# A sandwich of attention and a routed feed-forward layer: normalising moved to ScalarE, keys left unprojected, third parts shared by GpSimd and VectorE

### What does this kernel compute?

```python
h, s = 16, 16                                   # heads, head size; x is (4, 1024, 256)
x  = _layernorm(x)
xd = (x @ W_down).reshape(b, t, h, s)
keys    = einsum('bthk,hik->bthi', xd, tokeys) * scale
queries = einsum('bthk,hik->bthi', xd, toqueries) * scale
values  = einsum('bthk,hik->bthi', xd, tovalues)
attn = softmax(einsum('bqhs,bkhs->bhqk', queries, keys))
out = einsum('bhqk,bkhs->bqhs', attn, values).reshape(b, t, e) @ W_unify + b_unify
```

### What was edited?

- ScalarE normalises the chunks (scale and bias in one activation); GpSimd computes the bias, the negated mean times the inverse root.
- The two block-diagonal matrices of queries and keys are multiplied once into one, which makes the queries; the down projection itself serves as the keys. The values' matrix is multiplied once into W_unify, and the values are the down projection turned by TensorE. Values go to banks 6 and 7. The load of W_unify moves to the start.
- The queries' rests are subtracted from PSUM, the keys' from the copy in SBUF. The magnitudes are taken from the first parts, in one instruction for a chunk; in the last chunk in four, ahead of the bound, with three of its four subtractions behind the bound and one within it.
- Third parts: one instruction of VectorE for the queries, one of GpSimd for the keys.
- The stores of batch 1 are issued ahead of the first row loads, no longer behind them.

```diff
             store_parts(0)
+            store_parts(1)
             for c in range(CHUNKS):
                 sp.wait_ge(parts_stored[c], 16 * 2 * PARTS)
             row_loads(sp, 0, 0, rows_loaded[0], False)
-            with sp.Fori(1, B) as b:
+            with sp.Fori(2, B) as b:
                 store_parts(b)
...
+                pool.wait_ge(m_ready, 2 * U * (i + 1))
+                split = parts[c][:, PARTS:2 * PARTS, :, :].rearrange("p r u t -> p r (u t)")
+                pool.tensor_tensor(split[:, 2], rest[:, U:2 * U, :].rearrange("p u t -> p (u t)"), split[:, 1],
+                                   ALU.subtract).then_inc(k_rest_ready, 1)
...
-            more_constants()
             pool.wait_ge(v_copied, U * B * CHUNKS)
...
             for g in range(GROUPS):
                 values(0, g, True)
+            more_constants()
...
+            act.dma_start(wu[:, :, :], W_unify.rearrange("(u p) e -> p u e", p=P)).then_inc(w_attn, 16)
+
+            def normalise(b, c):
+                j = CHUNKS * b + c
+                if not isinstance(j, int) or j >= CHUNKS:
+                    act.wait_ge(t_done, U * (j - 1))
+                    act.sem_inc(held, 1)
+                act.wait_ge(shift_x_ready, j + 1)
+                for t in range(CT):
+                    k = CT * c + t
+                    ins = act.activation(xn[:, c % 2, t, :],
+                                         xall[:, bass.ds(TILES * b + k, 1), :].rearrange("p n e -> p (n e)"),
+                                         ACT.Identity, bias=shift_x[:, k:k + 1], scale=ln_x.rstd[:, k:k + 1])
+                ins.then_inc(xn_ready, 1)
...
             def chunk(b, c, first, last):
                 i = CHUNKS * b + c
+                if not first:
+                    act.wait_ge(rest_ready, 2 * U * (i - 1))
+                    act.sem_inc(held, 1)
                 for u in range(U):
                     act.wait_ge(wd_done, U * i + u + 1)
-                    act.copy(xdT[:, u, :], bank(2 + u)).then_inc(xdT_copied, 1)
+                    act.copy(xdT[:, c, u, :], bank(2 + u)).then_inc(xdT_copied, 1)
...
                     act.wait_ge(parts_stored[c], 16 * 2 * PARTS * b)
+                    act.wait_ge(h_taken, i - 1)
+                    act.sem_inc(held, 1)
                 for k in range(2 * U):
-                    act.wait_ge(qk_done, 2 * U * i + k + 1)
-                    act.copy(parts[c][:, (k // U) * PARTS, k % U, :], bank(4 + k)).then_inc(h_ready, 1)
+                    if k < U:
+                        act.wait_ge(q_done, U * i + k + 1)
+                    act.copy(parts[c][:, (k // U) * PARTS, k % U, :], bank(4 + k if k < U else k)).then_inc(h_ready, 1)
                 for u in range(U):
                     act.wait_ge(v_done, U * i + u + 1)
                     act.sem_inc(held, 1)
                     act.copy(vall[:, bass.ds(U * b + u, 1), c * CHUNK:(c + 1) * CHUNK].rearrange("p n t -> p (n t)"),
-                             bank(2 + u)).then_inc(v_copied, 1)
+                             bank(6 + u)).then_inc(v_copied, 1)
+                if not last:
+                    act.sem_inc(held, 1)
+                    normalise(b + 1, c)
...
-                for k in range(2 * U):
+                for k in ks:
                     w, u = divmod(k, U)
                     dve.wait_ge(h_ready, 2 * U * i + k + 1)
-                    dve.tensor_tensor(rest[:, k, :], bank(4 + k), parts[c][:, w * PARTS, u, :], ALU.subtract)
-                    dve.tensor_reduce(amax[:, bass.ds(CHUNKS * b + c, 1), k:k + 1].rearrange("p n k -> p (n k)"),
-                                      bank(4 + k), X, ALU.max,
-                                      apply_absolute_value=True).then_inc(rest_ready, 1)
+                    whole = bank(4 + u) if w == 0 else xdT[:, c, u, :]
+                    dve.tensor_tensor(rest[:, k, :], whole, parts[c][:, w * PARTS, u, :],
+                                      ALU.subtract).then_inc(rest_ready, 1)
+
+            def magnitudes(b, c):
+
+                dve.tensor_reduce(amax[:, bass.ds(CHUNKS * b + c, 1), :].rearrange("p n (w u) -> p (n w) u", w=2),
+                                  parts[c].rearrange("p (w r) u t -> p w r u t", w=2)[:, :, 0], X, ALU.max,
+                                  apply_absolute_value=True).then_inc(h_taken, 1)
...
             def last_parts(b, c):
 
                 i = CHUNKS * b + c
-                for k in range(2 * U):
-                    w, u = divmod(k, U)
-                    dve.wait_ge(m_ready, 2 * U * i + k + 1)
-                    dve.tensor_tensor(parts[c][:, w * PARTS + 2, u, :], rest[:, k, :],
-                                      parts[c][:, w * PARTS + 1, u, :], ALU.subtract).then_inc(l_ready, 1)
+                dve.wait_ge(m_ready, 2 * U * i + U)
+                split = parts[c].rearrange("p (w r) u t -> p w r (u t)", w=2)
+                dve.tensor_tensor(split[:, 0, 2], rest[:, 0:U, :].rearrange("p u t -> p (u t)"), split[:, 0, 1],
+                                  ALU.subtract).then_inc(l_ready, 1)
...
                 if last and c == CHUNKS - 1:
+                    last_magnitudes()
                     score_bound()
+                    first_rests(b, c, first, range(1, 2 * U))
+                else:
+                    first_rests(b, c, first)
+                    magnitudes(b, c)
                 last_parts(b, c)
...
-                    pe.wait_ge(rest_ready, 2 * U * i)
+                    pe.wait_ge(rest_ready, 2 * U * i - U)
                 pe.wait_ge(xdT_copied, U * (i + 1))
-                for k in range(2 * U):
-                    pe.matmul(bank(4 + k), bd[:, k, :], xdT[:, k % U, :], start=True, stop=True).then_inc(qk_done, 1)
+                for u in range(U):
+                    pe.matmul(bank(4 + u), bd[:, u, :], xdT[:, c, u, :], start=True, stop=True).then_inc(q_done, 1)
 
                 for u in range(U):
                     for t in range(CT):
-                        ins = pe.matmul(bank(2 + u)[:, t * P:(t + 1) * P], xdT[:, u, t * P:(t + 1) * P],
-                                        bd[:, 2 * U + u, :], start=True, stop=True)
+                        ins = pe.transpose(bank(6 + u)[:, t * P:(t + 1) * P], xdT[:, c, u, t * P:(t + 1) * P],
+                                           ident[:, :])
                     ins.then_inc(v_done, 1)
...
                     if first:
+                        pe.wait_ge(rest_ready, 2 * U * B * CHUNKS - U)
                         pe.wait_ge(ends_ready, GROUPS)
```

More of the change, by code:

```diff
@@ L77, in build @@
         tokn = sb("tokn", [P, 3 * U, P // S, S])
-        bd = sb("bd", [P, 3 * U, P])
+        bd = sb("bd", [P, U, P])
+        wvu = sb("wvu", [P, U, E])
         spread = sb("spread", [P, PP * P], BF16)
-        wu = sb("wu", [P, U, E])
         bu = sb("bu", [P, 1, E])
@@ L112, in build @@
         ln_x, ln_y, ln_r, ln_t, ln_v = (Norm(k) for k in ("ln_x", "ln_y", "ln_r", "ln_t", "ln_v"))
+        shift_x = sb("shift_x", [P, TILES])
         shift_y = sb("shift_y", [P, B, TILES])
@@ L142, in build @@
         xnT = part([P, U, CHUNK])
-        xdT = part([P, U, CHUNK])
+        wu = part([P, U, E], start=REGION // 2)
+        xdT = part([P, 2, U, CHUNK], start=REGION - 4 * CT * E - 2 * U * CHUNK)
         qrows = [part([P, JH, T], BF16, start=0 if g == 0 else None) for g in range(GROUPS)]
@@ L195, in build @@
         shift_zeroed = sem("shift_zeroed")
-        bdT_done = sem("bdT_done")
+        bd_done = sem("bd_done")
         bd_ready = sem("bd_ready")
         held = sem("held")
+        shift_x_ready = sem("shift_x_ready")
+        h_taken = sem("h_taken")
+        k_rest_ready = sem("k_rest_ready")
+        h_partly = sem("h_partly")
         xn_ready = sem("xn_ready")
@@ L203, in build @@
         xdT_copied = sem("xdT_copied")
-        qk_done = sem("qk_done")
+        q_done = sem("q_done")
         h_ready = sem("h_ready")
@@ L267, in build @@
         BLOCKS_MADE, ZEROS_MADE, ALL_MADE = 5, 7, 23
-        W_ATTN = 1 + 3 * U
-        W_FFN_COUNT = 3 + U + 2 + 3 + 2 + 2 + 2 + 2
+        W_ATTN = 2 + 3 * U
+        W_FFN_COUNT = 2 + U + 2 + 3 + 2 + 2 + 2 + 2
         LEVELS = 3
@@ L313, in store_parts @@
                 for c in range(CHUNKS):
-                    sp.wait_ge(l_ready, 2 * U * (CHUNKS * b + c + 1))
+                    sp.wait_ge(l_ready, CHUNKS * b + c + 1)
+                    sp.wait_ge(k_rest_ready, CHUNKS * b + c + 1)
                     for w in range(2):
@@ L350, in _, with across @@
             safe_or(sp, row_maxima)
-            def vec(v, n):
+            def across(v, n):
                 return v.rearrange("(a n) -> a n", a=1).broadcast_to([n, v.shape[0]])
             def small_weights():
-                sp.dma_start(wu[:, :, :], W_unify.rearrange("(u p) e -> p u e", p=P)).then_inc(w_ffn, 16)
                 sp.dma_start(mixk[:, :, :], mix_kernel.rearrange("k (u p) -> p k u", p=P),
@@ L366, in vectors @@
             def vectors():
```

(87 more changed lines are left out.)

### Where does the old version spend its time?

The page is one execution under the profiler, slowest core; times in us unless marked ns, Lnnn a source line. Parts: engine busy times, 40 slices in busy tenths (PEclk is TensorE's granted clock), DMA queues, the critical chain, the costliest instruction groups (busy, mean ns, idle before and its releaser), DMA issues.

```text
span 836.9 us, 18454 instructions
## 1 busy us (share of the span) xinstructions
PE 756.0 (90%) x7290; PEld 356.2 (43%) x7294; DVE 318.8 (38%) x771; ACT 616.8 (74%) x783; POOL 130.2 (16%) x138
## 2 busy tenths in 40 slices
PE   3999879999999999999999999999968997989870
PEld 1555433333333333333333333333854755657360
DVE  7899830011011001101100110110865678676674
ACT  1554469999999999999999999998044453573411
POOL 5332230000000000000000000000110144433333
PEclk9999989999999999999999999999979999999995
DMA  4476564574366346416623641600000000001011
GB/s 146 164 137 196 178 143 63 58 97 58 61 72 78 44 56 76 59 20 75 76 31 45 76 55 23 76 0 0 1 1 0 1 1 25 26 0 51 0 51 50
DMA packets 43918, 49.62 MB, mean 59 GB/s; under 512 B 9334, under 2 KB 31295, under 8 KB 43879
## 3 DMA queue, kind: packets, MB, share of 16 engines
q1 hardware_dynamic: 42742, 48.81, 34.1%
q10 hardware_dynamic: 1136, 0.31, 0.2%
HBM read 31.93 MB, written 17.17 MB: 59 GB/s over the span
## 4 chain that ended last, share of the span: by engine, by line
PE 64%; DVE 16%; issue 7%; ACT 6%; DMA 2%; SPq 1%; POOL 1%; another core or an unknown queue 1%; POOLq 0%; DVEq 0%; ACTq 0%
PE psum L1283 26%; PE psum L1267 24%; PE psum L1400 5%; ACT region L626 4%; PE psum L1373 2%; DVE region L1002 2%; PE psum L1323 2%; DMA qk_parts<-comb 2%; PE psum L1346 1%; DVE amax L817 1%; DVE comb L816 1%; DVE ln_v_stats L758 1%; PE psum L1192 1%; DVE vall L1037 1%; DVE ln_t_stats L758 1%
## 5 line engine op out<-in xcount | busy, mean ns | idle before, releaser
L626 ACT ACTIVATE region<-psum 128x1024 f32<-128x1024 f32 x512 | 469.5, 1143 | 5.6 <-PE psum L1267 5.6
L1283 PE MATMUL psum<-region 128*32 128x512 f32 x2048 | 270.0, 599 | 3.1 <-ACT region L626 0.8
L1267 PE MATMUL psum<-region 99*32 99x512 bf16 x4096 | 270.3, 382 | 2.3 <-issue 2.3
L1267 PEld LDWEIGHTS psum<-region 99*32 99x32 bf16 x4096 | 116.9, 96 | 214.6 <-issue 149.4
L912 DVE STREAM_TRANSPOSE region<-psum 128x512 f32<-128x512 f32 x32 | 22.9, 717 | 422.9 <-PE psum L1283 422.8
L1283 PEld LDWEIGHTS psum<-region 128*32 128x32 f32 x2048 | 53.7, 109 | 89.1 <-ACT region L626 55.7
L494 POOL COPY region<-vall 128x512 f32 (+1 forms) x16 | 9.7, 613 | 403.2 <-PE psum L1283 403.1
L1400 PE MATMUL psum<-w,vall 128*128 128x256 f32 x320 | 71.0, 380 | 0.0
L1373 PE MATMUL psum<-region,w 128*128 128x512 f32 x128 | 62.6, 612 | 5.0 <-DVE vall L1037 5.0
L1400 PEld LDWEIGHTS psum<-w,vall 128*128 128x128 f32 x320 | 60.6, 190 | 10.6 <-issue 2.4
L706 ACT ACTIVATE region<-region,shift_v,ln_v_rstd 128x256 f32<-128x256 f32 x32 | 16.6, 589 | 55.4 <-DVE shift_v L1086 55.4
(11 more groups left out here) (139 smaller groups left out, 622.7 us busy)
## 6 DMA issues: line engine op xcount, KB each, us to landing
region<-qk_parts SPq DMA_DIRECT2D x192, 128.0 KB
qk_parts<-comb SPq DMA_DIRECT2D x48, 256.0 KB, 3.0
xall<-in_L_attn_x SPq DMA_DIRECT2D x8, 512.0 KB, 3.5
out<-region SPq DMA_DIRECT2D x8, 512.0 KB, 2.9
w<-in_L_ffn_W SPq DMA_DIRECT2D x1, 512.0 KB
w<-in_L_ffn_W SPq DMA_DIRECT2D x2, 256.0 KB
shift_parts<-zeros SPq DMA_DIRECT2D x1, 384.0 KB, 2.3
region<-shift_parts SPq DMA_DIRECT2D x14, 24.0 KB
```

The lines of the kernel that those rows point to most:

```text
L626: act.activation(probs[:, s % PROBS, :], bank(2 * SLOT[s], 2), ACT.Exp, scale=SCALE).then_inc(exp_done, 1)
L1267: ins = pe.matmul(bank(2 * SLOT[s] + c)[strip:strip + 32, :], krows[g][0:ROWS, j, kt * P + strip:kt * P + strip + 32], qrows[g][0:ROWS, j, ...
L1283: ins = pe.matmul(bank(6 + c)[j * 32:(j + 1) * 32, :], vst[g][:, kt, j, :], probs[:, (m * JH + j) % PROBS, c * CHUNK:(c + 1) * CHUNK], sta ...
```

### How fast was the old version?

| what | value |
| --- | --- |
| time, median of 3 runs (lowest, highest) | 839.87 us (838.36, 842.03) |
| the profiled execution, its span | 838.64 us, 836.9 us |
| busy in the span: TensorE, ScalarE, VectorE, GpSimd | 756.0, 616.8, 318.8, 130.2 us |
| first cast of chunk 0, of the last chunk (L604) | 25.34 us, 102.20 us |
| first scores (L1267) | 111.50 us |
| ScalarE, one activation of 128x256 (L706) | 589 ns |
| ScalarE, one cast of 128x512 from PSUM (L604) | 587 ns |
| VectorE, 128x512 in the front: subtraction L816, magnitude L817, third part L827 | 684, 681, 693 ns |
| GpSimd, one cast of 128x512 (L476) | 626 ns |
| chain of waits: the one wait for stores (parts to memory) from 60.91 us | 10.21 us |

### What was expected?

The prediction took TensorE's round with ScalarE's six copies, 9.3 us, to bound the front's chunks: 839.9 less 11 (seven chunks) less 2 (end) plus 0.5 (start), with some waiting for stores, gives 828 us, range 821 to 835.

### What happened to the run time?

Run time went down by 0.67%.

The changed kernel takes 835.08 us (median of 6 runs, 833.67 to 835.58) against 839.82 us before (6 runs), a ratio of 0.9933 (95% interval 0.9913 to 0.9954; the two medians alone give 0.9944): 4.74 us faster, where 12 were forecast, and just above the range.

| stretch | before | after | gain | forecast |
| --- | --- | --- | --- | --- |
| start to the first cast of chunk 0 | 25.34 | 25.30 | 0.0 | -0.5 |
| first cast of chunk 0 to that of the last chunk | 76.86 | 71.40 | 5.5 | 11 |
| first cast of the last chunk to the first scores | 9.30 | 10.05 | -0.75 | 2 |
| first scores at | 111.50 | 106.75 | 4.75 | 12.5 |

The account below looks back on a forecast made before the run.

Parts of the forecast that it names:

- 10 us wait behind the row loads: In the front, the 10 us wait for stores behind the row loads mostly goes, part of it already in the 10.98.
- The sum of the prediction: Whole kernel: 839.9 - 11 - 2 + 0.5 gives 827.5 us; some waiting for stores at the faster pace makes it 828.
- A round of TensorE and ScalarE of 9.3 us: One chunk of the front: down projection 3.7, turns 1.1, one product 0.86, six copies 3.5, small gaps, 9.3 us.
- ScalarE's normalisations cost nothing: In each chunk, four normalisations of about 0.55 us each run while TensorE does the next down projection, costing nothing.
- The strongest way to slower: ScalarE's normalisations land inside the round, 2.4 us a chunk: 11.7 us a chunk, 843 us; chance of slower 0.04.
- VectorE at 8.5 us a round, with room on GpSimd: In each chunk VectorE loses normalising (1.7 us) and half the third parts (1.2 us), to about 8.5 us; GpSimd has room.
- The end, 2 us won: Last cast to first score, 9.3 us, falls about 2 us: maxima read from casts, three subtractions behind the bound.
- The start, 0.5 us lost: The kernel's start loses about 0.5 us to one more weight load and two copies ahead.

### Why was the prediction right in its rounds and wrong in the sum?

**The main cause of the missing gain is the wait for stores in the queue behind the row loads.** The prediction said of a 10 us wait behind the row loads that it "mostly goes", since the change issues the stores of batch 1 ahead of them, and its sum kept 0.5 us (827.5 to 828) for all waiting for stores. That step failed. The row loads (twelve, 1.57 MB, for the first attention step) took some 13 us, at 115 to 129 GB/s, and the next stores in their queue are held: before the change those of chunk 2, after it those of chunk 4 (chunks counted from 0). The 10 us were those of the stores from issue to landing; ScalarE, which writes the parts that are stored, waited 3.1 us for them at chunk 4 before and 6.0 us at chunk 6 after, since chunks now follow one another every 9.1 us and leave less room. With the old order put back alone the kernel took 835.9 us, 0.8 more than the change, with a wait of 7.2 us at chunk 4. With the same twelve loads issued in four portions between the stores, that wait was gone, the first casts of the first and the last chunk lay 63.97 us apart and not 71.40, and the kernel took 827.6 us, 7.45 us better than the change.

Up to the first scores 12.5 us were forecast and 4.75 came. Of the 7.75 that are missing, the wait and the clock behind it make 7.4 and a gap ahead of the scores 3.3 (below); shorter rounds (1.9, with the loads in portions), the magnitudes (0.6) and the start (0.5) give 3.0 back. The sum of the prediction, 839.9 - 11 - 2 + 0.5, is 827.4 and not 827.5, and nothing hangs on that.

**The clock behind the wait was not in the sum.** While chunk 6 waited, TensorE idled 7.1 us; the granted clock was 0.88 from 75 to 90 us and 0.84 from 90 to 105, part at 1.2 and part at 2.4 GHz, and the next down projection took 5.8 us for 3.7. In the kernel before, with its wait of 3.1 us, the clock was 1.00 from 30 to 105 us. With the loads in portions it was 1.00 from 75 to 90 us, and that projection 3.70.

**A round of TensorE and ScalarE of 9.3 us was right.** Counted as two products less, turns for the values' products, and six copies of ScalarE in a row, it measured 9.13 to 9.14 us in undisturbed chunks. With the loads in portions the seven rounds took 63.97 us, where 7 x 9.3 is 65.1.

**That ScalarE's normalisations cost nothing was right.** Four take 2.07 us and run while TensorE does the down projection. The strongest way to slower, a round of 11.7 us with them inside, did not occur.

**VectorE at 8.5 us a round, with room on GpSimd, was wrong in mechanism, and cost little.** The round was 10.03 us, of which its third part, 2.77 us long behind GpSimd's and 1.08 after it, waited 1.69; without that the round would be some 8.3 us, an estimate from these rows. The keys' third part on GpSimd (2.13 us) and the queries' on VectorE (1.1 us more) ran one after the other, never at once. The Trainium skill, "SBUF — State Buffer", section "SBUF: two separate sides", calls the port pair that the two engines share an exclusive lock, also for an instruction of VectorE with two SBUF inputs against one of GpSimd that reads SBUF; the trace agrees, by the series of 2.13 and 1.08 us. With all third parts on VectorE, in 2.27 us, the round was 9.54 us and the time 833.7 us, which these runs do not tell from the change's 835.1; with the loads in portions as well, 827.0 us, no more than the portions alone bring. So the series cost nothing that these runs resolve.

**The end, 2 us won, was right for VectorE and wrong for TensorE.** The flag says whether the bound allows the usual path; every engine branches on it ahead of the attention. From the last chunk's first cast to the flag's end it took 5.15 us instead of 7.74, so the magnitudes brought 2.6 us. But from the flag to the first scores TensorE took 4.90 us instead of 1.56, and 0.75 us were lost in all. The gap hangs on where TensorE's instructions lie: with 140 idle instructions put ahead of its program, and the rest of the code as it was, it was 1.66 us; with the branch behind the flag left out, 1.03. Neither run won the time back: they took 843.3 us, starting 7.2 us late, and 853.9 us, with stops inside the attention. That a load of instructions fills the gap fits the transfers: in the five kernels with a gap of 4.65 to 5.04 us (the change, the loads in portions, all third parts on VectorE, both, the old order) one transfer of 16 KB of the queue q8, which carries instructions, lies between flag and scores (at 103 to 104 us in the change); in the three with 1.03 to 1.66 us none does. That it is TensorE's is argued. The prediction costed the instructions, and took their place in memory for free.

**The start, 0.5 us lost, was not seen.** The first cast came at 25.30 for 25.34 us: the extra load and the two copies lay in idle time of ScalarE. Profiles of kernels with the same start put it at 24.0 to 25.3 us, so that a loss of 0.5 us can't be told there.

### What carries over to other kernels?

Here 13 us of loads held the stores behind them in the queue, and moving them behind other stores only picked other stores to be held: cut such a block into portions that fit between the deadlines, and count deadlines at the new, faster pace. Before sharing subtractions on SBUF between VectorE and GpSimd, look in a trace whether the second one ends a fixed time after the first: here the shared third parts took 2.13 and 1.08 us in series, and VectorE alone did them in 2.27. When code behind a branch or in a long loop changes its place, compare the idle times put down to "issue" and the counts of instruction transfers before trusting a sum of durations.

### What did the runs show of the hardware that was not expected?

Taking code out cost time here: leaving out one branch, with the path behind it that is not taken, raised the instruction transfers of one queue from 21 to 47 and the time from 835.1 to 853.9 us. That the place of TensorE's code does this is argued, not shown. The Trainium skill, "Advanced Engine Details and Errata", section "ISA Cache", gives lines of 16 KB, 256 instructions; the 0.77 MB in 47 transfers agree with the 16 KB.

Semaphore increments are not free on TensorE: 140 of them at the start put its first product from 9.71 to 22.26 us, so that each took at least 0.09 us, and at most 0.16 (22.26 over 140).

Two kinds of transfers of one queue ran at different rates: the row loads, 128 KB into 16 partitions each, at 115 to 129 GB/s, the stores, 256 KB from 128 partitions, at 340 to 380. No run separates the partitions from the direction and the size.
